# Grams of batch tiles 0 and 1 split by sample over the two row halves of TensorE, and a short look ahead in the orders of ScalarE and VectorE

**Trace summary.** One profiled execution on the slowest core, in us unless ns is written; L12 is line 12 of the kernel. 1 busy time (PEld: TensorE's weight loads), 2 busy tenths in 40 slices (PEclk: granted clock), 3 DMA queues, 4 the chain that ended last, 5 costly groups with the idle time before them and its releaser, 6 DMA issues.

```text
span 232.6 us, 3422 instructions
## 1 busy us (share of the span) xinstructions
PE 217.1 (93%) x1094; PEld 177.3 (76%) x1094; DVE 154.8 (67%) x357; ACT 145.7 (63%) x274; POOL 128.9 (55%) x210
## 2 busy tenths in 40 slices
PE   8886979998899999999969999999999999999894
PEld 8774858676787887878848888888888777888683
DVE  2558769842978388687787957888756664741742
ACT  3539369704989387759948969998864574631200
POOL 5788888887888888888788878883000000000000
PEclk9999999999999999999997999999999999999999
DMA  6697999483657513648642887767556614132000
GB/s 200 164 306 228 290 360 302 135 257 104 201 197 224 137 23 103 152 117 301 180 139 33 260 301 218 253 214 219 169 174 206 176 29 139 33 88 58 3 0 0
DMA packets 14695, 38.93 MB, mean 167 GB/s; under 512 B 3417, under 2 KB 4769, under 8 KB 14573
## 3 DMA queue, kind: packets, MB, share of 16 engines
q1 hardware_dynamic: 11140, 35.22, 47.5%
q0 software_dynamic: 3328, 3.41, 7.5%
q10 hardware_dynamic: 209, 0.08, 0.1%
HBM read 37.31 MB, written 1.39 MB: 166 GB/s over the span
## 4 chain that ended last, share of the span: by engine, by line
PE 45%; POOL 25%; DMA 13%; issue 7%; ACT 3%; SPq 3%; DVE 3%; POOLq 0%; ACTq 0%
PE slot L967 38%; POOL E L737 22%; PE slot L941 6%; DMA gram_dram<-G 6%; DMA x_in<-gram_dram 4%; POOL pace L745 4%; SPq L719 3%; DMA E<-emb,row_idx 2%; ACT G L803 1%; ACT w_hi L760 1%; DMA x_idx<-idx 1%; DVE G L885 1%; DVE slot L904 1%; DVE x_lo L864 1%; ACT x_hi L777 1%
## 5 line engine op out<-in xcount | busy, mean ns | idle before, releaser
L737 POOL DMA_INDIRECT E<-emb,row_idx x104 | 110.1, 1058 | 30.0 <-POOL pace L745 26.5
L967 PE MATMUL slot<-w_hi,x_hi 128*128 128x500 f32 (+5 forms) x256 | 103.1, 403 | 11.0 <-DVE x_lo L868 8.3
L967 PE MATMUL slot<-w_lo,x_hi 128*128 128x500 f32 (+5 forms) x256 | 100.5, 392 | 0.0
L967 PE MATMUL slot<-w_hi,x_lo 128*128 128x500 f32 (+5 forms) x256 | 100.1, 391 | 0.0
L832 DVE TENSOR_TENSOR w_lo<-w_raw,w_hi 128x500 fp32r<-128x500 f32 (+5 forms) x128 | 81.0, 671 | 24.7 <-ACT w_hi L760 24.0
L760 ACT CAST w_hi<-w_raw 128x1000 fp32r<-128x1000 f32 (+5 forms) x64 | 65.6, 1029 | 28.3 <-PE slot L967 24.5
L967 PEld LDWEIGHTS slot<-w_hi,x_hi 128*128 128x128 f32 (+2 forms) x256 | 48.6, 190 | 25.5 <-DVE x_lo L868 11.3
L967 PEld LDWEIGHTS slot<-w_hi,x_lo 128*128 128x128 f32 (+2 forms) x256 | 48.7, 190 | 10.1
L967 PEld LDWEIGHTS slot<-w_lo,x_hi 128*128 128x128 f32 (+2 forms) x256 | 48.7, 190 | 8.9
L791 ACT COPY ET<-T 32x256 f32<-32x256 f32 (+1 forms) x77 | 42.4, 551 | 1.8
L941 PEld LDWEIGHTS slot<-ET 64*128 64x128 f32 x256 | 22.7, 187 | 6.0 <-issue 3.1
(11 more groups left out here) (29 smaller groups left out, 41.7 us busy)
## 6 DMA issues: line engine op xcount, KB each, us to landing
w_raw<-w SPq DMA_DIRECT2D x26, 501.0 KB
w_raw<-w SPq DMA_DIRECT2D x26, 500.0 KB
w_raw<-w SPq DMA_DIRECT2D x4, 457.9 KB
w_raw<-w SPq DMA_DIRECT2D x4, 457.0 KB
E<-emb,row_idx POOLq DMA_INDIRECT x104, 3.7
gram_dram<-G SPq DMA_DIRECT2D x4, 338.0 KB
w_all<-w SPq DMA_DIRECT2D x1, 1001.0 KB, 7.1
w_raw<-w SPq DMA_DIRECT2D x2, 411.0 KB
```

Of the source, the lines that this page charges most:

```text
L737: nc.gpsimd.indirect_dma_start(out=E[:, k % ER, j, :], out_offset=None, in_=emb_rows, in_offset=bass.IndirectOffsetOnAxis(ap=row_idx[:, at ...
L967: last = nc.tensor.matmul(slot[s][:, q * BANK:q * BANK + CHUNKS[h][q][1]], x, w[:, cols], start=(first and m == 0), stop=(end and m == 2))
```

**Starting point.**

| what | before |
|---|---|
| time, median of 3 runs | 234.7 us (234.5 to 235.21) |
| the profiled execution, its own time | 234.45 us |
| its span | 232.6 us |
| TensorE matmul busy (PE) | 217.1 us, 93% |
| VectorE busy (DVE) | 154.8 us, 67% |
| ScalarE busy (ACT) | 145.7 us, 63% |
| GpSimd busy (POOL) | 128.9 us, 55% |
| gram matmuls (L941), 256 records, busy | 25.7 us |
| ET copies, ScalarE (L791) and VectorE (L873), busy | 42.4 us and 19.6 us |
| granted TensorE clock, mean | 0.991 |

**Reference program.**

```
sparse_embed = emb_tables[field_idx[None, :], x_sparse]      # 512 x 26 x 64
z = sparse_embed.reshape(B, N_FIELDS * K)                    # 1664 columns
gram = jnp.einsum('bik,bjk->bij', sparse_embed, sparse_embed)
inner = gram[:, iu, ju]                                      # 325 pairs i < j
dnn_in = jnp.concatenate([x_dense, z, inner], axis=-1)       # 2002 columns
h = jax.nn.relu(dnn_in @ w1 + b1)                            # w1: 2002 x 2002
out = jax.nn.sigmoid(h @ w2 + b2)
```

**Modification.** For tiles 0 and 1 the samples of one tile are split: samples whose index within a block of 32 is below 16 go to the lower 64 partitions of ET, the others to the upper 64, and a round holds one gram group from either half, into two PSUM banks. Tiles 2 and 3 stay as they were, one tile on each half. ET is laid out with pairs of gram groups next to each other, the parts of T that one copy moves are of 1, 3, 2 and 1 groups in place of 1, 2, 2, 1 and 1, and the copies of tiles 0 and 1 are halved. One more product-to-round mix goes with it (one product after each round in place of one after two). When the model picks an operation for ScalarE or VectorE, it now looks 0.5 us ahead: if a more urgent operation becomes ready before the picked one would end, it takes a short one or waits. Two early loads of w1 are released at another point.

```diff
+LOOK = 0.5
-ET_PARTS = [(LAST, LAST + 1), (0, 2), (2, 4), (4, 5), (5, 6)]
-GRAM_ROUNDS = ([((bt, rnd, rnd % 2),) for bt in (0, 1) for rnd in range(ROUNDS)]
+ET_PARTS = [(LAST, LAST + 1), (0, 3), (3, 5), (5, 6)]
+SPLIT = (0, 1)
+GRAM_ROUNDS = ([((bt, rnd, 0), (bt, ROUNDS // 2 + rnd, 1)) for bt in SPLIT for rnd in range(ROUNDS // 2)]
                + [((2, rnd, 0), (3, rnd, 1)) for rnd in range(ROUNDS)])
...
-    todo += p4 + p5[:3] + q4[:1] + mixed(gram({0}), p5[3:] + q4[1:], 2)
-    todo += q5[:1] + mixed(gram({1}), q5[1:] + inner_0[:1], 2)
+    todo += p4 + p5[:3] + q4[:1] + mixed(gram({0}), p5[3:] + q4[1:])
+    todo += q5[:1] + mixed(gram({1}), q5[1:] + inner_0[:1])
...
-    if op[0] == "et" and et_wide(op[2]):
-        return 0.65 if engine == "act" else 0.46
+    if op[0] == "et":
+        n = et_groups(op[2]) * (0.5 if op[1] in SPLIT else 1.0)
+        return 0.19 + 0.11 * n if engine == "act" else 0.16 + 0.11 * n
...
-            elif m < EARLY + 2:
-                load(m, e_landed[m - EARLY])
+            elif m == EARLY:
+                load(m, e_landed[1])
...
-            at = step_at([("gram", n)], 0.3 * rest)
+            at = step_at([("gram", n)], 0.17 * rest)
...
-        run(engine, min(can, key=lambda op: (wanted(op), str(op))))
+        best = min(can, key=lambda op: (wanted(op), str(op)))
+        near = [op for op, at in ready[engine].items() if at <= clock[engine] + LOOK and op not in can]
+        near = [op for op in near if wanted(op) < wanted(best) and ready[engine][op] < clock[engine] + length(engine, best) - 0.1]
+        if near:
+            at = min(ready[engine][op] for op in near)
+            short = [op for op in can if clock[engine] + length(engine, op) <= at + 0.1]
+            if not short:
+                clock[engine] = min(at, max(others, clock[engine]) + 0.02)
+                continue
+            best = min(short, key=lambda op: (wanted(op), str(op)))
+        run(engine, best)
...
-        ET = sb("ET", [P, GROUPS, 4, Q], F32)
+        ET = sb("ET", [P, GROUPS // 2, 4, Q, 2], F32)
...
+            if half is None:
+                to, s = ET[64 * r + Q * h:64 * r + Q * h + Q], slice(0, Q)
+            else:
+                to = ET[64 * half + Q * h:64 * half + Q * h + Q, GROUPS // 4 * r:GROUPS // 4 * (r + 1)]
+                s = slice(Q // 2 * half, Q // 2 * (half + 1))
...
+        def gram_operand(bt, group):
+            if bt in SPLIT:
+                half, n = divmod(group, GROUPS // 2)
+                return ET[64 * half:64 * half + 64, GROUPS // 4 * bt + n // 2, :, :, n % 2]
+            return ET[64 * (bt % 2):64 * (bt % 2) + 64, group // 2, :, :, group % 2]
...
                         for bt, rnd, b in GRAM_ROUNDS[n]:
-                            r = bt % 2
-                            e = ET[64 * r:64 * r + 64, PER_BANK * rnd + q]
+                            e = gram_operand(bt, PER_BANK * rnd + q)
```

More of the change, by code:

```diff
@@ L164, in cell_at, with et_groups @@
     return cell_of(step[2], t, h)
-def et_wide(part):
-    return ET_PARTS[part][1] - ET_PARTS[part][0] > 1
+def et_groups(part):
+    return ET_PARTS[part][1] - ET_PARTS[part][0]
 def part_of(g):
@@ L176 @@
 PE_LEN = {"product": 1.38, "gram": 0.98}
-ACT_LEN = {"hi": 1.05, "x24": 0.55, "x_hi": 0.43, "et": 0.43, "evac": 0.25, "park": 0.62}
-DVE_LEN = {"lo": 0.70, "turn": 0.46, "x24": 0.60, "x_lo": 0.44, "et": 0.34, "evac": 0.27, "park": 0.70, "drain": 0.86}
+ACT_LEN = {"hi": 1.05, "x24": 0.55, "x_hi": 0.43, "evac": 0.25, "park": 0.62}
+DVE_LEN = {"lo": 0.70, "turn": 0.46, "x24": 0.60, "x_lo": 0.44, "evac": 0.27, "park": 0.70, "drain": 0.86}
 HOP = 0.08
@@ L252, in gather @@
                 pool_at = max(pool_at, done["turn", k - ER] + HOP)
-            pool_at += (1.3 if k < 2 else 1.49) * GROUP_GATHERS[ARRIVALS[k][1]]
+            pool_at += (1.3 if k < 2 else 1.50) * GROUP_GATHERS[ARRIVALS[k][1]]
             e_landed.append(pool_at + 2.3)
@@ L262, in et_ops @@
     def et_ops(bt, parts=range(len(ET_PARTS))):
-        return [("et", bt, p, i, h) for p in parts for i in range(2 if ET_PARTS[p][0] == LAST else 4) for h in (0, 1)]
+        return [("et", bt, p, i, h, v) for p in parts for i in range(2 if ET_PARTS[p][0] == LAST else 4) for h in (0, 1)
+                for v in ((0, 1) if bt in SPLIT else (None,))]
     def evac_ops(n, bt=None):
@@ L310, in update @@
                 at = all_done([("x_lo", bt, g) for g in range(a, b)])
-                free = all_done([("gram", n) for n in gram_rounds(bt - 2)]) if bt >= 2 else 0.0
+                free = all_done([("gram", n) for b in SPLIT for n in gram_rounds(b)]) if bt >= 2 else 0.0
                 if at is not None and free is not None:
@@ L657, in x24_copy, with et_copy @@
             return to[:, :, a, :], T6[64 * a:64 * a + 64, bt % 2, :, h, :]
-        def et_copy(bt, part, i, h):
+        def et_copy(bt, part, i, h, half):
             r = bt % 2
             a, b = ET_PARTS[part]
-            to = ET[64 * r + Q * h:64 * r + Q * h + Q]
+            if half is None:
[3 more added lines that the diff above has]
+                s = slice(Q // 2 * half, Q // 2 * (half + 1))
             if a == LAST:
-                src = X24[64 * h + Q * i:64 * h + Q * i + Q, r, :].rearrange("k (j s) -> k j s", j=4)
-                return to[:, :, :, 4 * WIDE + i].rearrange("k s j -> k j s"), src
+                src = X24[64 * h + Q * i:64 * h + Q * i + Q, r, :].rearrange("k (j s) -> k j s", j=4)[:, :, s]
+                return to[:, :, :, 4 * WIDE + i, :].rearrange("k s j v -> k j s v"), src.rearrange("k j (s v) -> k j s v", v=2)
             if b == a + 1:
[L668 to L672, removed]
+                src = T[Q * i:Q * i + Q, r, a, h, :].rearrange("k (j s) -> k j s", j=4)[:, :, s]
+                return to[:, :, :, 4 * a + i, :].rearrange("k s j v -> k j s v"), src.rearrange("k j (s v) -> k j s v", v=2)
+            src = T[Q * i:Q * i + Q, r, a:b, h, :].rearrange("k g (j s) -> k g j s", j=4)[:, :, :, s]
+            at = to[:, :, :, 4 * a:4 * b, :].rearrange("k s j (g i) v -> k g j s i v", i=4)
+            return at[:, :, :, :, i, :], src.rearrange("k g j (s v) -> k g j s v", v=2)
+        def gram_operand(bt, group):
[3 more added lines that the diff above has]
+            return ET[64 * (bt % 2):64 * (bt % 2) + 64, group // 2, :, :, group % 2]
         def gram_view(bt, s, bank):
@@ L695, in _ @@
                     ph, t, h = PIECES[USED[m]]
-                    if EARLY <= m < EARLY + 2:
-                        sp.wait_ge(e_landed[m - EARLY], 16 * GROUP_GATHERS[ARRIVALS[m - EARLY][1]])
+                    if m == EARLY:
+                        sp.wait_ge(e_landed[1], 16 * GROUP_GATHERS[ARRIVALS[1][1]])
                     if m >= RAW:
@@ L729, in _ @@
             nc.gpsimd.memset(ones[:], 1.0).then_inc(ones_ready, 1)
-            nc.gpsimd.memset(ET[:, :, :, FIELDS:Q], 0.0).then_inc(et_pad_ready, 1)
+            nc.gpsimd.memset(ET[:, :, :, FIELDS:Q, :], 0.0).then_inc(et_pad_ready, 1)
             pool.wait_ge(idx_ready, 1)
@@ L787, in _ @@
                 if op[0] == "et":
-                    bt, part, i, h = op[1:]
+                    bt, part, i, h, half = op[1:]
                     if bt >= 2:
-                        act.wait_ge(gram_done, last_round(bt - 2) + 1)
-                    nc.scalar.copy(*et_copy(bt, part, i, h)).then_inc(et_by_act, 1)
+                        act.wait_ge(gram_done, last_round(SPLIT[-1]) + 1)
+                    nc.scalar.copy(*et_copy(bt, part, i, h, half)).then_inc(et_by_act, 1)
                 if op[0] == "park":
@@ L869, in _ @@
                 if op[0] == "et":
-                    bt, part, i, h = op[1:]
+                    bt, part, i, h, half = op[1:]
                     if bt >= 2:
-                        dve.wait_ge(gram_done, last_round(bt - 2) + 1)
-                    nc.vector.tensor_copy(*et_copy(bt, part, i, h)).then_inc(et_by_dve, 1)
+                        dve.wait_ge(gram_done, last_round(SPLIT[-1]) + 1)
+                    nc.vector.tensor_copy(*et_copy(bt, part, i, h, half)).then_inc(et_by_dve, 1)
                 if op[0] == "park":
```

**Forecast.** The prediction took TensorE to set the time from 80 us on. From 234.7 us it took off 7.1 us of gram rounds and added 1 us of waits at grams, giving 228.6 us, between 226.0 and 232.0.

**After the run.** The kernel now needs 3.1% less time.

The changed kernel takes 227.16 us (226.5 to 227.59) against 234.6 us for the kernel before in the same comparison; the ratio is 0.9691, with a 95% interval of 0.9635 to 0.9747. The profiled execution took 226.93 us, with a span of 225.1 us against 232.6 us.

A forecast was written before the change was run, and what follows sets the result against it.

The forecast's parts named there:

- The rounds: 16 of 0.98 us become 8 of 1.07, 7.1 us off TensorE: Grams of tiles 0 and 1 on TensorE: 15.7 us of one-half rounds become 8.6 us of paired rounds, 7.1 us less.
- A round of 1.07 us: Paired rounds of tiles 0 and 1 take 1.07 us for 16 records, as those of tiles 2 and 3 did before.
- the stride: Operands of the gram matmuls: their new stride of two could lengthen the records; no size given.
- 1 us of waits at grams, because a paired round fills both banks: Between paired rounds TensorE must wait for eight evictions, with one product of 1.36 us between; 1 us charged.
- The wait for tile 1's grams stays, with the lower clock behind it: TensorE's 2.01 us wait for the trip through DRAM, then clock 0.76, stays because the same products fill the trip.
- The margin of the later products holds: Products of tiles 2 and 3 come earlier against the same gather pace; TensorE, without wait there before, was taken to stay so.
- The strongest way to slower: evictions behind twice as many half-sized ET copies: Each of 8 paired rounds starts 1.2 us late, 9.6 against 7.1 us, plus 1.5 us at lower clock: 238.7 us; slower 0.08.
- some 23 us of work in 23 us: VectorE and ScalarE, busy 23.51 and 22.89 us of the 30.10 us gram stretch, have almost no room once it shortens to 23 us.
- the wider copies for tiles 2 and 3 and the look ahead a help: Wider ET copies for tiles 2 and 3 and the look ahead should help VectorE and ScalarE in the shortened stretch; no size given.

**Why the prediction was right, and where it was off.**

The prediction was 228.6 us with a range of 226.0 to 232.0: 234.7 less 7.1 us of gram time on TensorE and plus 1 us of waits. Measured were 227.16 us, 3.1% under the kernel before. The main cause is the one it named: the grams of tiles 0 and 1 run on both row halves of TensorE at once. With everything but that split in place the kernel took 0.9965 of the time before, against 0.9691 with it, so that 2.7 of the 3.1 per cent hang on it. The split does not bring this by itself: with the look ahead set to zero beside it the kernel took 0.9822 of the time before, and with the old layout of ET beside it 1.0136.

- **The rounds: 16 of 0.98 us become 8 of 1.07, 7.1 us off TensorE.** Right within 0.2 us: in the stretch of these rounds TensorE was busy for 29.66 us before and 22.73 us after, 6.9 us less with the same products. That the alternation of the halves matters was shown by issuing the four matmuls of one half ahead of the four of the other: the round rose from 1.12 to 1.68 us, and the kernel took 0.9937 of the time before in place of 0.9691. The Trainium skill, page "TensorEngine Tiling (Array Packing)", section "Key Properties", says that different tiles of the array can load weights and multiply in parallel; the trace agrees, with 1.96 us for sixteen records on one half and 1.12 us for sixteen that alternate.
- **A round of 1.07 us.** Mis-sized by 0.05 us. The new layout makes the gram operands stride over two elements; with the old layout put back the rounds took 1.07 us, with the new one 1.12 us, for all 16 paired rounds, the 8 of tiles 0 and 1 and the 8 of tiles 2 and 3. Tiles 2 and 3 pay it too, eight times 0.05 or 0.4 us. The prediction had named the stride as a risk only.
- **1 us of waits at grams, because a paired round fills both banks.** Right in kind, too small: the waits at grams and the products among them went from 0.45 us (0.23 and 0.22) to 2.18 us (0.27, 1.32 and 0.59), 1.7 us more. The 1.32 us stand where two rounds follow each other with no product between, the 0.59 us where ScalarE made x_hi of tile 0, for which it had waited 1.69 us on the trip through DRAM, and two copies ahead of its four evictions. With the look ahead set to zero the last wait was 1.41 us.
- **The wait for tile 1's grams stays, with the lower clock behind it.** The wait stayed at 2.01 us to the digit. The lower clock did not: 121 to 128 us had 0.76 before, and the profile after has 1.00 behind the wait, 1.58 us gained that the sum did not hold. This can't be credited to the change: with the halves issued one after the other, the clock fell there again behind a wait of 2.45 us. The profile after has its drop at 10.7 to 14.0 us instead, where TensorE waits again before long: beside the kernel with the halves in turn, which has the same orders and no drop there, it was 1.8 us behind at 16.7 us and 0.3 us behind at 21.1 us. So the drop cost 1.58 us in the one profile and little in the other, which is luck.
- **Nothing in the sum for the time ahead of the grams.** The first gram came 1.28 us earlier. The point moved by 1.2 us between two kernels with the same orders ahead of it, so one pair of profiles shows little. But the four profiles with the new layout of ET have it at 77.92 to 79.12 us and the four with the old one at 79.74 to 81.74 us, which points to the shorter copies.
- **The total.** Rounds and waits together gave 5.2 us in the profiles where the sum had 6.1, and the stretch of the rounds of tiles 2 and 3 took 0.5 us more, which the sum did not hold. By these alone the time would have been about 229.9 us (an estimate, 234.6 - 5.2 + 0.5), above the forecast; the 1.58 and the 1.28 us brought it under. The mechanism was right, and the closeness of the number is in part luck.
- **The margin of the later products holds.** It did: TensorE had no wait in the 58.88 us behind tile 1's trip through DRAM. But the prediction did not say on what it hung. With ET laid out as before and the same orders, copies of 32x384 on ScalarE took 891 in place of 541 ns, ScalarE was busy 55.10 of 60 us, TensorE waited 1.32 and 2.55 us for x_lo, and the kernel took 1.0136 of the time before. Under these orders the split pays only with the shorter copies.
- **The strongest way to slower: evictions behind twice as many half-sized ET copies.** It did not come. There are 168 copies in place of 144, and they take 52.8 us in place of 68.3 us. VectorE and ScalarE, for which it feared some 23 us of work in 23 us, were busy 17.83 and 18.88 of 24.91 us. The prediction called the wider copies for tiles 2 and 3 and the look ahead a help; it did not count that two samples now stand side by side in ET, by which the same copies of 32x384 on ScalarE take 541 in place of 891 ns.

**What to carry to other kernels.**

A matmul that contracts over half of the rows should find a neighbour in the queue on the other half: the order within a round alone was worth 0.56 us in 1.68. When the bounding engine gets shorter, look at the engines that feed it in the same stretch; here the copies had to become a third shorter, or the gain would have turned into waits under the same orders. And orders made by a model are a part of the kernel: the same rule for picking the next operation helped one plan, by at most 1.3%, and made another 1.4% slower, so each change of lengths asks for a look at what now stands behind what in every queue.

**What the runs showed of the hardware that was not expected.**

- A ScalarE copy that scatters 32x384 elements took 891 ns when each written element stood alone and 541 ns when two stood together; 32x128 took 418 and 306 ns. The Trainium skill, page "SBUF — State Buffer", in its note on cachelines, says that SBUF, the on-chip memory that holds ET, has 16-byte lines and that at least two accesses to a line are needed for the full bandwidth. The trace agrees so far as copies of two neighbouring fp32 values took 27 to 39% less time than copies of single ones; no run here tried four.
- TensorE's fp32 operands with a stride of two elements cost 0.05 us in a round of 1.07 us, and 0.10 us in two rounds on one half each (2.06 against 1.96 us).
- Sixteen gram records on the two halves took 1.12 us with the halves in alternation, 1.68 us with four matmuls on one half and then four on the other, and 2.06 us all on one half, in the same layout of ET.
- A wait of 2.01 us of TensorE was followed by a stretch at a mean of 0.76 of the clock (matmuls every 0.42 us, the 1.2 GHz level, against 0.23 us at 2.4 GHz) in the profile before, and by no drop in the profile after, which has one behind a wait of 1.94 us near its start. The length of the wait alone does not tell which it will be, and the drop of the profile before cost 1.58 us.
